# Expert rows added by the scatter into four DRAM sums a token, in place of six rows a token

### What is the reference?

```python
scores = sigmoid(x @ gate_w.T) + gate_bias          # 64 experts, best 4 of 8 groups kept
topk_w, topk_i = top_k(masked_scores, 6)
topk_w = topk_w / (topk_w.sum(-1) + 1e-8)
comb = zeros(T, 64).at[arange(T)[:, None], topk_i].add(topk_w)
h = silu(x @ eg_w) * (x @ eu_w)                     # for each expert, INTER = 128
routed = einsum('eti,ehi,te->th', h, ed_w, comb)
out = layernorm(x + shared + routed)
```

### Which lines change?

The scatter of expert results gets an adding operation and goes to four sums a token. Even and odd blocks, and the two tiles of a block, use different sums, and a scatter waits until the one two blocks earlier, which has the same sums, has landed. The sums (9.4 MB with 512 KB of spare rows beside it) are first written with zeros by 19 DMAs of 512 KB from SyncE, in the router's loop; before its first scatter GpSimd waits for them. The last loop loads 512 KB a tile, adds two to two, and TensorE adds two sums in place of three.

```diff
-    ys = nc.dram_tensor("expert_rows", (TOK * TOPK + SPARES * P, D), F32).ap()
+    ys = nc.dram_tensor("expert_sums", (TOK + P, SUMS, D), F32).ap()
...
+            no_sums = xe[:, 0, 0, 0:D].rearrange("p (a d) -> p a d", a=1).to_broadcast([P, SUMS, D])
+            sp.dma_start(ys[TOK:TOK + P, :, :], no_sums).then_inc(S["sums_zero"], 16)
+
             def load_rest(t, n, u):
                 if not isinstance(t, int) or t >= 2:
                     load_c(t, n, u)
+                sp.dma_start(sums_of(t), no_sums).then_inc(S["sums_zero"], 16)
...
             sp.wait_ge(S["pads_out"], 16 * (EXPERTS + 1))
+            sp.wait_ge(S["sums_zero"], 16 * (TILES + 1))
...
                 sp.dma_start(si6[:, u, :, :].rearrange("p k d -> p (k d)"),
-                             part_of(ys, t, P * TOPK).rearrange("(p k) d -> p (k d)", k=TOPK)).then_inc(ys_in[u], 16)
+                             sums_of(t).rearrange("p k d -> p (k d)")).then_inc(ys_in[u], 16)
...
             def send_y(s, v, u):
+                if isinstance(s, int) and s == 0:
+                    pool.wait_ge(S["sums_zero"], 16 * (TILES + 1))
                 pool.wait_ge(S["y_ready"], s + 1)
+                wait(pool, y_sent[(u + 2) % RING], 32 * (v + u // 2))
                 settled(pool, S["pool_settled"])
                 for i in range(2):
-                    pool.indirect_dma_start(ys, bass.IndirectOffsetOnAxis(ap=ids2[:, u, i:i + 1], axis=0),
-                                            ye[:, u, i, :], None).then_inc(y_sent[u], 16)
+                    pool.indirect_dma_start(ys.rearrange("t k d -> (t k) d"), bass.IndirectOffsetOnAxis(ap=ids2[:, u, i:i + 1], axis=0),
+                                            ye[:, u, i, :], None, compute_op=ALU.add).then_inc(y_sent[u], 16)
...
-                dve.tensor_copy(ids2[:, u, :], kept_ids[:, u, :])
+                dve.tensor_tensor(ids2[:, u, :], kept_ids[:, u, :], const["sum"][:, 2 * (u % 2):2 * (u % 2) + 2], ALU.add)
...
-                dve.tensor_tensor(si6[:, u, 0:3, :], si6[:, u, 0:3, :], si6[:, u, 3:6, :], ALU.add).then_inc(S["f_pairs"], 1)
+                dve.tensor_tensor(si6[:, u, 0:2, :], si6[:, u, 0:2, :], si6[:, u, 2:4, :], ALU.add).then_inc(S["f_pairs"], 1)
...
-                for k in range(3):
-                    last = pe.matmul(banks[u][:, 0:D], ident, si6[:, u, k, :], start=False, stop=(k == 2))
+                for k in range(SUMS // 2):
+                    last = pe.matmul(banks[u][:, 0:D], ident, si6[:, u, k, :], start=False, stop=(k == SUMS // 2 - 1))
```

More of the change, by code:

```diff
@@ L62 @@
 RING = 4
+SUMS = 4
 AHEAD = 3
@@ L74 @@
                   ("causal", SEQ), ("dist", SEQ), ("decays", HEADS), ("experts", EXPERTS), ("groups", NGROUP),
-                  ("before", P), ("ones", P), ("region", EXPERTS), ("tile", 2), ("spare", SPARES)):
+                  ("before", P), ("ones", P), ("region", EXPERTS), ("tile", 2), ("spare", SPARES), ("sum", SUMS)):
     CONST_AT[_name] = (_n, _w)
@@ L211, in program @@
                  "rows_ready counted counts_start zeros_set ids_made kept_h2 "
-                 "tab values_set rows_mm slots_set pads_out "
+                 "sums_zero tab values_set rows_mm slots_set pads_out "
                  "sh_up_mm sh_silu sh_act sh_down_mm sh_added "
@@ L299, in program @@
         assert _n <= ARENA_W
-        si6, _n = carve(0, [E_SLOTS, TOPK, D], "u k d")
+        si6, _n = carve(0, [E_SLOTS, SUMS, D], "u k d")
         of, _n = carve(_n, [E_SLOTS, D], "u d")
@@ L312, in part_of, with sums_of @@
             return dram[bass.ds(t * rows, rows), :] if not isinstance(t, int) else dram[t * rows:(t + 1) * rows, :]
+        def sums_of(t):
+            return ys[bass.ds(t * P, P), :, :] if not isinstance(t, int) else ys[t * P:(t + 1) * P, :, :]
         def cols_of(ap, t):
@@ L467, in _ @@
             pool.memset(counts[:, 0, :], 0.0).then_inc(S["counts_start"], 1)
-            pool.iota(ids[:, :, :], [[P * TOPK, TILES], [1, TOPK]], base=0, channel_multiplier=TOPK).then_inc(S["ids_made"], 1)
+            pool.iota(ids[:, :, :], [[P * SUMS, TILES], [0, TOPK]], base=0, channel_multiplier=SUMS).then_inc(S["ids_made"], 1)
             pool.wait_ge(S["half_set"], 1)
@@ L1336, in shape_constants @@
     put("tile", p + P * np.arange(2)[None])
-    put("spare", TOK * TOPK + p + P * np.arange(SPARES)[None])
+    put("spare", (TOK + p) * SUMS + 0 * np.arange(SPARES)[None])
+    put("sum", np.arange(SUMS)[None])
     return c
```

### What did one profiled run look like?

One profiled execution on the slowest core, in us unless ns is written; L12 is line 12 of the kernel. 1 busy time (PEld: TensorE's weight loads), 2 busy tenths in 40 slices (PEclk: granted clock), 3 DMA queues, 4 the chain that ended last, 5 costly groups with the idle time before them and its releaser, 6 DMA issues.

```text
span 771.6 us, 18229 instructions
## 1 busy us (share of the span) xinstructions
PE 642.3 (83%) x4372; PEld 531.1 (69%) x4373; DVE 448.4 (58%) x1611; ACT 301.3 (39%) x634; POOL 427.4 (55%) x495
## 2 busy tenths in 40 slices
PE   5788879999987787777633999999999999996585
PEld 4576656777775676665522887888887888885453
DVE  2655538888864877887742444544454545554474
ACT  0012145565553766566501333333333333332022
POOL 2455536666660577777770355555555555556243
PEclk9899999999986979999856999999999999999699
DMA  9566517665542344342222577686666665553894
GB/s 313 195 208 221 179 60 188 167 155 142 144 134 91 93 131 135 123 130 96 104 103 75 171 220 231 182 258 185 214 217 208 199 184 164 163 164 103 285 408 172
DMA packets 85816, 133.36 MB, mean 173 GB/s; under 512 B 13584, under 2 KB 65040, under 8 KB 85776
## 3 DMA queue, kind: packets, MB, share of 16 engines
q1 hardware_dynamic: 64560, 88.96, 39.4%
q0 software_dynamic: 13440, 36.83, 12.9%
q10 hardware_dynamic: 7776, 7.08, 2.7%
HBM read 134.21 MB, written 54.83 MB: 245 GB/s over the span
## 4 chain that ended last, share of the span: by engine, by line
PE 33%; issue 22%; SPq 16%; POOL 13%; DVE 6%; DMA 4%; ACT 3%; ACTq 1%; POOLq 0%; DVEq 0%
PE bank L1271 10%; PE bank L1287 5%; SPq L420 4%; SPq L428 4%; SPq L103 3%; PE bank L1081 3%; POOL shared L503 3%; POOL dispatched_rows L523 3%; POOL rs L474 3%; PE bank L1249 3%; PE bank L1215 3%; DMA xe<-dispatched_rows 2%; ACT dsp L645 2%; PE bank L1185 2%; POOL sc L511 1%
## 5 line engine op out<-in xcount | busy, mean ns | idle before, releaser
L533 POOL DMA_INDIRECT expert_rows<-shared,ids x172 | 164.9, 958 | 145.4 <-DVE shared L1040 114.5
L1271 PE MATMUL bank<-shared,pr 128*128 x688 | 163.5, 381 | 0.0
L1271 PEld LDWEIGHTS bank<-shared,pr 128*128 128x128 f32 x688 | 124.7, 191 | 13.6
L1030 DVE TENSOR_SCALAR kept_ids<-xe,lowest,cst 128x1 uint32<-128x1 uint32 x172 | 39.1, 269 | 157.1 <-ACT pr L660 138.9
L523 POOL DMA_INDIRECT dispatched_rows<-dsp,desti x108 | 106.7, 988 | 31.8 <-issue 30.9
L474 POOL TENSOR_TENSOR rs<-ve,minus_half 128x1 f32<-128x1 f32 x72 | 49.7, 691 | 113.8 <-DVE ve L727 112.2
L654 ACT ACTIVATE pr<-bank 128x512 f32<-128x512 f32 x86 | 51.3, 597 | 106.1 <-PE bank L1249 106.0
L1287 PE MATMUL bank<-shared,pr 128*128 x344 | 88.4, 380 | 0.0
L660 ACT ACTIVATE pr<-bank 128x256 f32<-128x256 f32 x86 | 32.9, 383 | 99.1 <-PE bank L1271 99.1
L1249 PE MATMUL bank<-cst,xe 128*128 128x128 f32 x344 | 53.2, 278 | 17.6 <-DMA xe<-dispatched_rows 17.6
L1249 PEld LDWEIGHTS bank<-cst,xe 128*128 128x128 f32 x344 | 42.5, 143 | 29.6 <-issue 13.2
(11 more groups left out here) (168 smaller groups left out, 1204.3 us busy)
## 6 DMA issues: line engine op xcount, KB each, us to landing
shared<-w_moe SPq DMA_DIRECT2D x172, 384.0 KB
xe<-dispatched_rows SPq DMA_DIRECT2D x172, 129.0 KB
shared<-expert_rows SPq DMA_DIRECT2D x18, 768.0 KB, 5.6
dispatched_rows<-xe SPq DMA_DIRECT2D x65, 129.0 KB, 2.9
shared<-patches_t SPq DMA_DIRECT2D x18, 384.0 KB, 3.3
shared<-patches SPq DMA_DIRECT2D x18, 384.0 KB, 4.0
shared<-v_rows SPq DMA_DIRECT2D x96, 72.0 KB
expert_rows<-shared,ids POOLq DMA_INDIRECT x172
```

The lines of the kernel that those rows point to most:

```text
L533: pool.indirect_dma_start(ys, bass.IndirectOffsetOnAxis(ap=ids2[:, u, i:i + 1], axis=0), ye[:, u, i, :], None).then_inc(y_sent[u], 16)
L1271: last = pe.matmul(banks[2 + u % 2][:, i * 2 * INTER:(i + 1) * 2 * INTER], xeT[:, u % 2, i, c, :], w[:, c * 2 * INTER:(c + 1) * 2 * INTER] ...
```

### How long did it take before?

| what | value |
|---|---|
| median of 3 runs | 772.35 us (768.05 to 773.41) |
| profiled execution, its span | 773.39 us, 771.6 us |
| busy PE, DVE, ACT, POOL | 642.3, 448.4, 301.3, 427.4 us |
| mean granted TensorE clock | 0.935 of full |
| L533 scatter of expert rows on POOL | 172 times, 958 ns each |
| L454 load of six rows a token | 18 times, 768 KB, median 5.6 us to landing |
| L1047 add of three rows to three (128x768) | 0.95 us each |
| router's loop (340 to 400 us), DMA busy share, moved | 0.29, 102 GB/s |
| last loop (716 to 771 us), DMA busy share, moved | 0.81, 301 GB/s |

### What was expected?

TensorE was taken to bound the expert loop, and GpSimd's power plus VectorE's statistics the last loop. 772.35 - 3 (last loop) + 1 (zeros) + 1 (end of the scatter stage) = 771 us, range 763 to 806 us.

### What happened to the run time?

New time over old: 1.0649, so slower.

The changed kernel takes 823.35 us (median of 4 runs, 819.69 to 826.31) where the kernel before takes 772.49 us: a ratio of 1.0649, 95% interval 1.0609 to 1.0689. It is 51 us slower. The profiled execution has a span of 822.6 us against 771.6.

A forecast was written before the change was run, and what follows sets the result against it.

The forecast's parts named there:

- 2.2 us of issue in a block: Expert loop: two scatters issue in 2.2 us, leaving 2.7 us to spare for one waiting on two blocks back.
- the danger: Expert loop: an adding scatter must read and write, so landing may slow; chance of over 1% slower 0.37.
- The prediction's way to the other side: Expert loop: landing at 5 us or more, or loaded DMA engines delaying rows and weights; kernel ends at 805 us.
- the 4 us that the prediction called harmless: Expert loop: if an adding scatter lands within 4 us nothing waits; only the stage's end pays, about 1 us.
- the bad case: Expert loop: landing at 5 us makes two blocks take 7.2 us, not 6.4; 34 us over 86 blocks.
- The other danger named: Expert loop: adding loads the DMA engines, 0.60 busy before, until rows and weights come late.
- about 3 were forecast: Last loop: about 2 us from an earlier first tile plus 1 to 2 us from less crowded transfers, together about 3 off.
- VectorE's add of expert rows lies beside the power on GpSimd: Last loop: shortening the add from 0.95 to about 0.64 us does not shorten a tile's 2.32 us round.
- 1 to 2 us had been forecast: Last loop: less crowding of the transfers gives perhaps this much over 18 tiles.
- about 2 us for the first tile: Last loop: first tile comes earlier, with a third less to load and add and two fewer TensorE passes.
- do not set the pace: Last loop: DMA engines, busy 0.81 of the time, are not the limit; GpSimd's power and VectorE's statistics fill the round.
- the 1 us forecast: Router's loop: 9.7 MB of zeros over about 120 us, beside a DMA share of 0.29, counted as 1 us.

### Why was the prediction wrong?

The forecast was 771 us, no change, in a range of 763 to 806 us; 823.35 us lies outside. Point by point:

**The main cause, and the step that failed: a scatter was taken to cost GpSimd as much as before.** The expert loop handles 86 blocks with two scatters each. The prediction counted 2.2 us of issue in a block for adding scatters too, as for plain ones, so TensorE stayed the limit and only the landing could do harm. It gave no reason for putting the extra issue at nothing. But GpSimd needs 1.56 us for an adding scatter of 128 rows of 1 KB, against 0.96 us for a plain one, and 0.30 us pass before the next. Two a block make 3.72 us, and a block took 3.3 us on average before, set by TensorE. The limit of the expert loop moved from TensorE to GpSimd's issue. With the adding operation alone put into the kernel before (its rows written with zeros first), and no other wait among the scatters, the loop from the first scatter to the last took 320.0 us in place of 283.8, with no idle time between scatters beyond those 0.30 us, and the kernel 816.86 us. With everything of the change but the adding operation, so that scatters overwrite and tokens miss expert results, the kernel took 772.4 us, as before. And with plain scatters and a filler operation of 0.58 us behind each on GpSimd it took 804.24 us, with no transfer changed. So about 36 of the 55 us that the loop lost are GpSimd's time (0.42 us a block times 86). The Trainium skill (Perfetto Trace Analysis, "DMA Instruction — SWDGE (GPSIMD)") says that the profiled window of such a DMA ends when the descriptors have been generated and not when the data have moved. By that, 0.6 us more are more work on descriptors, and the trace agrees as far as it goes: packets in the software queue go from 13440 to 29952 for the same 36.83 MB, since an adding scatter moves one row of 1 KB a packet and a plain one four. No run tells the work on descriptors from any other work of GpSimd in this time.

**The wait for landing was rightly named as the danger, and it is the second cause, not the first.** The changed kernel lets each scatter wait until the one two blocks back has landed. The prediction's way to the other side was a landing of 5 us or more behind the end of the issue, with 805 us as its price at 5 us. The profile gives the landing of 42 of the 172 adding scatters of the changed kernel, counted from the start of the issue: a median of 4.2 us, 3.7 to 7.1. Less the 1.56 us of the issue that is 2.7 us, 2.2 to 5.5, so the typical landing stayed within the 4 us that the prediction called harmless, and only late ones made GpSimd wait: before 18 of the 86 blocks it was idle for more than 0.35 us, 3.0 us at most. When the rule that each scatter waits for the one two blocks back was put into the kernel with the adding operation alone, the kernel went from 816.86 to 832.17 us and the loop from 320.0 to 335.2 us, with gaps of up to 2.3 us on GpSimd that end with a landing. That is 15 us, where the prediction had 34 us for the bad case. In the last third of the loop the wait costs nothing: blocks take 3.72 us there with and without it. Why landings are late only in the first two thirds isn't shown; the traffic is heavier there (177 GB/s at 570 to 640 us, 147 at 640 to 700 us in the changed kernel). The loop of the changed kernel took 3.5 us more than with the adding operation and this wait put into the kernel before. It is time in waits of the same kind, and why they are longer stays open. The last landing before the last loop came 0.8 us later than with plain scatters, where the prediction had counted 1 us.

**The other danger named, DMA engines so loaded that rows and weights come late, did not set the pace.** From 430 to 640 us their busy share rose from 0.66 to 0.71 in the kernel before to 0.89 to 0.91 in the changed one. In the run with the adding operation alone it was 0.88 to 0.97; that run held 3.72 us a block all the same, the pace of GpSimd's issue.

**The last loop gained 8.5 us where about 3 were forecast.** The step that failed here is that VectorE's add of expert rows lies beside the power on GpSimd, so that a shorter add does not shorten the round of a tile. It lies beside the power and holds it up. The power takes 0.55 us where no such add runs or the add starts after it, 0.93 us beside an add of 512 columns (0.68 us) and 1.19 us beside one of 768 columns (0.95 us) that started just before it: it ends 0.4 us after the add each time. The Trainium skill (GPSIMD Engine Reference, Specifications) says that GpSimd shares its SBUF interfaces with VectorE, with contention when VectorE has two SBUF inputs; the add has two, and the trace agrees. So a shorter add shortens the round, 2.32 to 2.07 us a tile, and the 17 rounds together by 4.3 us, where 1 to 2 us had been forecast. The way to the first power is 1.9 us shorter, close to the forecast of about 2 us for the first tile. The remaining 2.2 us are not the last loop's: from the issue of the last store to the end of the span it takes 2.5 to 2.6 us in the three kernels whose scatters add, also with the last loop as before, and 4.7 to 4.8 us in the four with plain scatters. What shortens it isn't shown. The shorter add alone was not enough, though: with it and the full 768 KB load the kernel took 771.85 us against 773.5 us for the kernel before, and the last loop 56.0 us against 56.1, since the loads then set the pace. The prediction's statement that the transfers of the last loop "do not set the pace" held only because the other limit stood just in front of it.

**The zeros cost more than the 1 us forecast.** The first scatter comes 3.7 us later with the zeros of the changed kernel, 19 writes of 512 KB or 10.0 MB (the prediction counted 9.7). With the same zeros but plain scatters it came 1.8 us later, and with about 15 MB 8.5 and 10.7 us later in two runs. The size is uncertain by a microsecond or two, as the start of the first scatter itself lies between 428.4 and 430.2 us in kernels without zeros.

The sum in place of the forecast, in the profiled executions: +3.7 us up to the first scatter, +36.3 for the issue, +18.7 for the wait on the scatter two blocks back (15.1 of them came with that wait alone), +0.8 for the last landing, -8.5 from the first load of the last loop to the end, in all 51.0 us more.

### What carries over to other kernels?

Before a transfer is given an extra operation, price it on the engine that issues it, and multiply by how often it is issued: GpSimd had only about 0.8 us a block to spare (3.3 less 2 x 1.26), and 2 x 0.6 us more turned it into the limit. When a transfer's landing is waited for, compare its slowest landings with the time left, and not only the typical one. Off the critical path is a matter of spare time, and spare time is a number to be worked out for each engine of the loop. When a stage has two limits close together, as the add with the power and the load in the last loop were, lowering one brings little, and the sum must name the next one.

### What did the runs show of the hardware?

- An indirect DMA that adds, 128 rows of 1 KB from SBUF to DRAM, occupies GpSimd for 1.555 to 1.61 us, a plain one for 0.954 to 0.972 us (up to 1.05 us with the filler operation behind each), each of 172 times, the adding one at DMA shares from 0.78 to 0.97.
- Its packets: 29952 against 13440 in the software queue, 96 more for each of the 172 adding scatters. The packet records show 128 data packets of 1024 bytes for an adding scatter and 32 of 4096 bytes for a plain one, four rows in one packet. The queue's share of the 16 engines goes from 12.9% of 771.6 us to 26.1% of 822.6 us, that is from 99.5 to 214.7 us, or 0.67 us of all engines more a scatter.
- From the start of its issue to its landing an adding scatter took a median of 4.2 us, 3.7 to 7.1 (the 42 scatters of the changed kernel for which the profile has it).
- A one-column power on GpSimd takes 0.55 us alone and is held until 0.4 us after VectorE's two-input add ends, when the add has started 0.03 to 0.18 us before it. Where the add started after the power, by 0.09 us or more, the power took its 0.55 us.
- The profile's idle time of 0.30 us between two scatters, put down to "issue", is the same for both kinds. Long gaps under that name can still be waits for a landing, as their ends 0.8 us after the completion records show.
